# Routed experts' gate and up products: weights stationary, rows streamed, hidden values produced turned

**Profile.** The page is one execution under the profiler, slowest core; times in us unless marked ns, Lnnn a source line. Parts: engine busy times, 40 slices in busy tenths (PEclk is TensorE's granted clock), DMA queues, the critical chain, the costliest instruction groups (busy, mean ns, idle before and its releaser), DMA issues. The chain is left out here.

```text
span 822.2 us, 19613 instructions
## 1 busy us (share of the span) xinstructions
PE 754.9 (92%) x7442; PEld 497.1 (60%) x7442; DVE 520.6 (63%) x1191; ACT 489.4 (60%) x914; POOL 310.4 (38%) x480
## 2 busy tenths in 40 slices
PE   6888999999999999998789899989999999999993
PEld 4454555555555555554546455667887878878652
DVE  3347688888888888875469775754444444444353
ACT  2345677777777877774345554545555556555343
POOL 3124345555555555554201871003232232232222
PEclk9998899999999999999999999999999999999997
DMA  4333121323132332100035774412332332323321
GB/s 126 92 78 47 33 46 47 78 48 78 46 80 46 78 47 47 28 14 14 2 107 162 232 247 149 162 56 40 52 46 47 47 49 50 47 46 46 66 96 64
DMA packets 72264, 59.38 MB, mean 72 GB/s; under 512 B 43248, under 2 KB 67056, under 8 KB 72176
## 3 DMA queue, kind: packets, MB, share of 16 engines
q1 hardware_dynamic: 65024, 48.79, 23.7%
q0 software_dynamic: 7152, 9.34, 6.9%
HBM read 31.04 MB, written 18.68 MB: 60 GB/s over the span
## 5 line engine op out<-in xcount | busy, mean ns | idle before, releaser
L1405 POOL DMA_INDIRECT acc<-y_sb,xin x39 | 60.5, 1552 | 216.5 <-ACT y_sb L1473 216.5
L1726 PE MATMUL ps<-wr,xr_hi 128*128 x624 | 129.3, 299 | 0.0
L1444 ACT ACTIVATE th<-ps 128x384 f32<-128x384 f32 (+1 forms) x118 | 58.0, 491 | 109.9 <-PE ps L1726 105.0
L1726 PE MATMUL ps<-xg_hi,wsh 128*128 128x512 f16 x320 | 102.7, 383 | 4.8 <-DVE xg_lo L1591 4.8
L707 DVE TENSOR_REDUCE a_qs<-ps 128x4 f16<-128x512 f32 x128 | 84.8, 688 | 18.1 <-PE ps L968 18.0
L707 DVE TENSOR_REDUCE c_qs<-ps 128x4 f16<-128x512 f32 x128 | 84.3, 694 | 16.2 <-PE ps L968 14.9
L1726 PE MATMUL ps<-wr,xr_lo 128*128 x312 | 93.4, 299 | 0.0
L551 ACT ACTIVATE a_pt<-ps 128x512 f32<-128x512 f32 x128 | 74.8, 596 | 26.0 <-PE ps L985 23.2
L1598 DVE SCALAR_TENSOR_TENSOR th<-th,ps 128x384 f32<-128x384 f32 (+1 forms) x118 | 65.3, 553 | 34.2 <-ACT th L1444 34.1
L551 ACT ACTIVATE c_pt<-ps 128x512 f32<-128x512 f32 x128 | 69.8, 602 | 18.2 <-PE ps L985 17.6
L1685 DVE COPY ht<-ps 128x512 f16<-128x512 f16 x39 | 16.6, 425 | 93.7 <-PE ps L1805 93.7
(11 more groups left out here) (207 smaller groups left out, 1689.8 us busy)
## 6 DMA issues: line engine op xcount, KB each, us to landing
wst<-in_wx SPq DMA_DIRECT2D x30, 640.0 KB, 4.7
xs<-zero SPq DMA_DIRECT2D x13, 387.0 KB, 4.6
xin<-xs SPq DMA_DIRECT2D x39, 129.0 KB, 2.1
acc<-x_row SPq DMA_DIRECT2D x4, 512.0 KB, 4.1
x_row<-acc SPq DMA_DIRECT2D x8, 256.0 KB, 5.0
out<-x_row SPq DMA_DIRECT2D x8, 256.0 KB, 2.1
x_row<-in_x SPq DMA_DIRECT2D x1, 1536.0 KB, 8.7
wst<-in_wqkvT SPq DMA_DIRECT2D x1, 768.0 KB, 5.0
```

Source lines behind the costliest of these rows:

```text
L1405: pool.indirect_dma_start(acc, bass.IndirectOffsetOnAxis(ap=row, axis=0), y_sb[:, n % 2, :], None, compute_op=ALU.add).then_inc(f_acc, 16)
L1444: act.activation(th[:, k % 2, 0:n], gate[:, k % 2, 0:n], ACT.Silu, scale=1.0 / WSCALE).then_inc(f_th, 1)
L1726: ins = pe.matmul(o, l[x], r[y], start=(first and n == 0), stop=(last and n == m - 1), skip_group_check=not (first and last))
```

**Old kernel.**

| what | before |
|---|---|
| time, median of 3 runs | 823.73 us |
| the profiled execution's own time | 822.2 us |
| its span | 822.2 us |
| PE busy | 754.9 us (92%) |
| PEld busy (weight loads, overlap PE) | 497.1 us (60%) |
| VectorE busy | 520.6 us (63%) |
| ScalarE busy | 489.4 us (60%) |
| mean granted TensorE clock | 0.977 |
| stretch 560 to 740 us: PE busy, granted clock | all of it, 1.00 |

**Computes.**

```
logits = einsum('th,eh->te', xt, w_router); scores = sigmoid(logits)
topk_w, topk_i = top_k(scores, 2); topk_w = topk_w / sum(topk_w)
gate = silu(einsum('th,eih->tei', xt, wg))
up   = einsum('th,eih->tei', xt, wu)
expert_out = einsum('tei,ehi->teh', gate * up, wd)
out = einsum('te,teh->th', comb, expert_out)
out = out + (shared experts, same form, all tokens)
```

**Change tried.** For the 39 routed tiles, each gate and up product is now made per 128 hidden values: the 128x128 block of the weights is the stationary operand, and the 128 rows of the turned tile are streamed. The result comes out with the hidden dimension on the partitions, which is how the down product needs it; the ten transposes of a tile and the two copies behind them are left out, and ScalarE and VectorE write `ht` directly (now with two buffers, one for even and one for odd tiles).

```diff
--- before.py
+++ after.py
@@ -1240,8 +1240,7 @@
     xr_hi, xr_lo = sb("xr_hi", [P, 2, EC, P], F16), sb("xr_lo", [P, 2, EC, P], F16)
     th = sb("th", [P, 2, GT])
     ht_hi, ht_lo = sb("ht_hi", [P, 2, GT], F16), sb("ht_lo", [P, 2, GT], F16)
-    hs = sb("hs", [P, 2, I], F16)
-    ht = sb("ht", [P, IC, 2, P], F16)
+    ht = sb("ht", [P, 2, 2, I], F16)
     y_sb = sb("y_sb", [P, 2, E])
     rev, reset, tile_rows = sb("rev", [P, NE]), sb("reset", [P, BE]), sb("tile_rows", [P, T // P])
     before, tile_no = sb("before", [P, NE, NE]), sb("tile_no", [P, TILES])
@@ -1249,7 +1248,7 @@
     above, ones = sb("above", [P, P], F16), sb("ones", [P, P], F16)
 
 
-    early = [y_sb[:].rearrange("p k c -> p (k c)"), hs[:].bitcast(F32).rearrange("p k c -> p (k c)")]
+    early = [y_sb[:].rearrange("p k c -> p (k c)"), ht[:].bitcast(F32).rearrange("p k r c -> p (k r c)")]
     sg, key = sb("sg", [P, B, NE]), early[1][:, 0:BE].rearrange("p (b e) -> p b e", e=NE)
     oh = [sb("oh0", [P, B, NE]), sb("oh1", [P, B, NE])]
     top, kmax = [sb("top0", [P, B]), sb("top1", [P, B])], sb("kmax", [P, B])
@@ -1283,7 +1282,6 @@
 
     yr = ps[:, 4, 0:E]
 
-    htp = [ps[:, 5 + 2 * k, :].bitcast(F16)[:, 0:(c1 - c0) * 2 * P] for k, (c0, c1) in enumerate(HALVES)]
     xrp = ps[:, 6, 0:E]
     rank, total = ps[:, 7, 0:BE], ps[:, 7, 256:256 + BE]
 
@@ -1298,7 +1296,6 @@
     f_up = sem("f_up")
     f_th, f_hid = sem("f_th"), sem("f_hid")
     f_hhi, f_hlo = sem("f_hhi"), sem("f_hlo")
-    f_hT, f_hTin = sem("f_hT"), [sem("f_hTin0"), sem("f_hTin1")]
     f_gdown, f_gy = sem("f_gdown"), sem("f_gy")
     f_down, f_y = sem("f_down"), sem("f_y")
     f_acc = sem("f_acc")
@@ -1499,12 +1496,9 @@
                     silu(HR + 2 * n + half, half, (c1 - c0) * P)
                     if half == 0 and k < TILES - 1:
                         x_high(n + 1, k + 1)
-                    hidden_high(HR + 2 * n + half, half, hs[:, 0, c0 * P:c1 * P])
+                    hidden_high(HR + 2 * n + half, half, ht[:, n % 2, 0, c0 * P:c1 * P])
                 if n:
                     y_out(n - 1)
-                act.wait_ge(f_hT, 2 * n + 1)
-                act.activation(ht[:, 0:HALVES[0][1], :, :].rearrange("p j r n -> p (j r n)"), htp[0],
-                               ACT.Copy).then_inc(f_hTin[0], 1)
 
             x_high(0, 0)
             routed_tiles(act, unit)
@@ -1679,16 +1673,8 @@
                                   xr_hi[:, k % 2, :, :].rearrange("p c n -> p (c n)"), ALU.subtract
                                   ).then_inc(f_xlo, 1)
 
-            def second_half_in(n):
-
-                dve.wait_ge(f_hT, 2 * n + 2)
-                dve.tensor_copy(ht[:, HALVES[1][0]:, :, :].rearrange("p j r n -> p (j r n)"), htp[1]
-                                ).then_inc(f_hTin[1], 1)
-
             def unit(n, i, m, k):
-                if m or k:
-                    second_half_in(n - 1)
-                else:
+                if k == 0:
                     add_group(EG - 1)
                 for half in range(2):
                     c0, c1 = HALVES[half]
@@ -1696,11 +1682,10 @@
                     swiglu(h, half, (c1 - c0) * P)
                     if half == 0 and k < TILES - 1:
                         x_low(n + 1, k + 1)
-                    hidden_low(h, half, hs[:, 1, c0 * P:c1 * P], hs[:, 0, c0 * P:c1 * P])
+                    hidden_low(h, half, ht[:, n % 2, 1, c0 * P:c1 * P], ht[:, n % 2, 0, c0 * P:c1 * P])
 
             x_low(0, 0)
             routed_tiles(dve, unit)
-            second_half_in(TILES - 1)
             last_group()
             for k in range(LOADS * EG // NG, LOADS):
                 dve.wait_ge(c_ld[k], 16)
@@ -1789,28 +1774,19 @@
                 pe.wait_ge(f_hid, HR + 2 * n + half - 1)
                 c0, c1 = HALVES[half]
                 for dst, m in ((gate, 0), (up, 1)):
-                    ins = split_products(
-                        dst[:, half, 0:(c1 - c0) * P],
-                        [(xr_hi[:, k % 2, c, :], xr_lo[:, k % 2, c, :]) for c in range(EC)],
-                        [(w(m, 0, c * I + c0 * P, (c1 - c0) * P), w(m, 1, c * I + c0 * P, (c1 - c0) * P))
-                         for c in range(EC)])
+                    for j in range(c0, c1):
+                        ins = split_products(
+                            dst[:, half, (j - c0) * P:(j - c0 + 1) * P],
+                            [(w(m, 0, c * I + j * P, P), w(m, 1, c * I + j * P, P)) for c in range(EC)],
+                            [(xr_hi[:, k % 2, c, :], xr_lo[:, k % 2, c, :]) for c in range(EC)])
                 ins.then_inc(f_up, 1)
 
-            def h_T(n, half):
-                pe.wait_ge(f_hlo, HR + 2 * n + half + 1)
-                c0, c1 = HALVES[half]
-                for j in range(c0, c1):
-                    for r in range(2):
-                        o = (2 * (j - c0) + r) * P
-                        ins = pe.transpose(htp[half][:, o:o + P], hs[:, r, j * P:(j + 1) * P], id16[:])
-                ins.then_inc(f_hT, 1)
-
             def down(n, w):
-                for half in range(2):
-                    pe.wait_ge(f_hTin[half], n + 1)
-                if not isinstance(n, int) or n:
+                pe.wait_ge(f_hlo, HR + 2 * n + 2)
+                if n:
                     pe.wait_ge(f_y, n)
-                split_products(yr, [(ht[:, j, 0, :], ht[:, j, 1, :]) for j in range(IC)],
+                h = lambda j, r: ht[:, n % 2, r, j * P:(j + 1) * P]
+                split_products(yr, [(h(j, 0), h(j, 1)) for j in range(IC)],
                                [(w(2, 0, j * E, E), w(2, 1, j * E, E)) for j in range(IC)]).then_inc(f_down, 1)
 
             def weights_of(n):
@@ -1832,8 +1808,6 @@
                     group_down(EG - 1, HR - 1, STEPS - 1)
                 pe.wait_ge(f_xlo, n + 1)
                 tile_up(n, n, 0, w)
-                if n:
-                    h_T(n - 1, 1)
                 if n < TILES - 1:
                     x_T(n + 1)
                 tile_up(n, n, 1, w)
@@ -1843,15 +1817,11 @@
                 else:
 
                     pe.wait_ge(f_gy, 2 * EG)
-                h_T(n, 0)
                 w_last, w = w, w_next
             group_up(EG, HL, 0)
-            h_T(TILES - 1, 1)
             down(TILES - 1, w_last)
             for s in range(1, STEPS):
                 group_up(EG, HL + s, s)
-                if s == 1:
-                    pe.wait_ge(f_hTin[1], TILES)
                 group_down(EG, HL + s - 1, s - 1)
             group_down(EG, HL + STEPS - 1, STEPS - 1)
```

**Forecast.** TensorE's sequencer was expected to become the bound: 6.25 us of address computations, 0.7 read and 0.15 waits and x_T make 7.1 us a tile, +55 us over 39 tiles, less about 1 us: 878 us, range 850 to 896.

**Outcome.** Run time went up by 8.3%.

The changed kernel takes 892.21 us (median of 4 runs, 887.56 to 895.75) where the kernel before takes 823.95 us: ratio 1.0826, 95% interval 1.0771 to 1.0882. It is slower by 68 us, or 1.75 us for each of the 39 routed tiles.

The account below looks back on a forecast made before the run.

Parts of the forecast that it names:

- The array's own work falls from 5.68 to about 5.2 us a tile: Routed tiles on TensorE: ten transposes go, gate and up become 60 matmuls of 3.35 us; array work 5.68 to about 5.2 us.
- 39 x 0.48 and 1: 39 routed tiles: 0.48 us less array work each, plus about 1 us for the gone wait on the last transposes' copy.
- Fifty computations a tile instead of 26, at 0.125 us each: TensorE's sequencer, routed tiles: gate and up need 40 weight addresses, so 50 a tile; 50 x 0.125 = 6.25 us.
- The read of the expert's number blocks the sequencer for 0.7 us a tile: TensorE's sequencer, each routed tile: reading the expert's number blocks it from 642.9 until 643.6 us, 0.7 us a tile.
- The sum, 7.1 us a tile: Routed tiles: the sequencer becomes the bottleneck with 7.1 us a tile, 39 x (7.1 - 5.68) = +55 us; upper bound 7.5 us.
- waits and x_T: TensorE's sequencer, each routed tile: waits and the x_T matmuls add about 0.15 us to address computations and read.
- Costs an address computation of 46 ns: TensorE's sequencer: each distinct weight slice costs 46 ns; starts 0.12 to 0.13 us apart with one and a half matmuls between.
- The strongest way to the other side: Routed tiles: sequencer spacing can go below 0.12 us or fewer addresses are computed, array sets pace, 804 us; faster 0.11.
- The indirect DMA add bounds neither case: Whole kernel: the indirect DMA add sets the pace neither if the sequencer does nor if the array does; no size given.

**Why the prediction was right, and where its numbers were off.**

The forecast was 878 us, range 850 to 896; measured were 892.21 us. The main cause was the one named: the change turns the 24 wide matmuls of a tile's gate and up products into 60 narrow ones and their 16 weight slices into 40 blocks, each of which needs an address computed at run time. So TensorE's sequencer, until then hidden, sets the pace: with the same matmuls and the addresses computed only once, the changed kernel took 805.93 us and not 892.21 us.

- **The array's own work falls from 5.68 to about 5.2 us a tile.** Right. With addresses computed only once the changed kernel took 805.93 us and its tile 5.2 us; with constant experts, so without read and computations, 809.48 us. The kernel before with constant experts took 823.83 us. The array side of the change is thus worth 14 to 18 us; the forecast's 39 x 0.48 and 1 made 20. Removing transposes was a real gain, and was overpaid.
- **Fifty computations a tile instead of 26, at 0.125 us each.** Right in number and close in price: the trace has 50 between 702.5 and 709.0 us, 0.13 us each. With nearly all of them computed but the expert read only once the kernel took 861.01 us, so they cost 861.01 - 805.93 = 55 us, or 1.4 us a tile.
- **The read of the expert's number blocks the sequencer for 0.7 us a tile.** Right: with the read left out of each tile, and the weight blocks shifted so that their addresses still had to be computed, the steady tile fell from 7.50 to 6.80 us. The kernel took 861.01 us, 31 us less: 38 x 0.7 = 27 us for the read, and a few for the 52 addresses fewer that its last tiles computed.
- **The sum, 7.1 us a tile.** Low: 7.50 us by the trace. The term mis-sized is "waits and x_T", put at 0.15 us. The computations are 0.124 us apart in the median, so 50 of them are 6.2 us, where 6.25 were forecast, and the read is 0.7 us, as forecast. The remaining 0.6 us of a steady tile are distances between computations that are longer than 0.124 us, at waits and at every few computations besides; what makes the latter stays open. With 7.50 in place of 7.1 us the forecast's own sum would have been 894 us.
- **"Costs an address computation of 46 ns", at one and a half matmuls each.** This reading was wrong, though the sum did not rest on it. It treats the rest of the 0.125 us as the matmuls' share. Twenty more computations with not one matmul more cost 102 us, 0.13 us each; the estimate from 46 ns was 36 us. The computation owns the whole spacing: three matmuls with 0, 2 and 3 computations among them come 0.17, 0.25 and 0.37 us apart, the first being the array's limit.
- **The strongest way to the other side: the array sets the pace, 804 us, if fewer addresses are computed or their spacing can be less.** The first is what the two kernels without them did (805.93 and 809.48 us); the changed kernel as given computes all 50.
- **The indirect DMA add bounds neither case.** True for the changed kernel. In the faster kernel with constant experts TensorE's `x_T` matmuls and loads waited 7 times, 2.1 us in all, for a tile's rows, whose load waits for an earlier add: little, but not nothing.

In sum, by differences of the medians: from 823.8 us with constant experts in the kernel before, less 17.9 us for the array, plus 55.1 us for the computations, plus 31.2 us for the read and those 52 computations, to 892.2 us. These runs come from more than one chip; the kernel before took 823.95 to 825.34 us on them, so each term may be off by a microsecond or two. What inside the sequencer fills the time between the recorded 46 ns and the 0.125 us spacing was not isolated.

**What to carry to other kernels.**

Before splitting matmuls into narrower ones, count the operands whose address depends on a register: here each distinct one took 0.125 to 0.13 us of the sequencer, while a 128-column matmul with its load took 0.056 us, so cutting the register-addressed weights of a tile from 16 slices into 40 blocks moved the limit from array to sequencer. Take a sequencer instruction's price from the spacing of its starts in a burst that runs ahead of the engine, not from its recorded duration. If such narrow products are wanted, the addresses have to be computed once and reused (805.93 us when all tiles shared them), and the read of the index should have work queued ahead of it: in the kernel before, where the sequencer ran ahead, the read cost nothing that the tile's 5.68 us show. No run here tries the narrow products with a different expert in each tile and fewer computations.

**What the runs showed of the hardware.**

- An address computation is recorded as 46 ns but holds the sequencer 0.125 to 0.13 us; a matmul or weight load that merely uses a register's address is as fast as one with a constant address (0.056 us from start to start in both).
- Reading one number from SBUF into a register is recorded as 0.30 + 0.15 + 0.02 us and cost 0.7 us of time a tile where the sequencer had no lead (7.50 against 6.80 us). Where it had a lead, in the kernel before, leaving out the read and all 26 computations left the tile at 5.68 us.
- Where the sequencer sets the pace, the array's clock need not matter: with 70 computations a tile took 10.07 us at a mean granted clock of 0.87 (parts at 1.2 GHz) and 10.08 us at 1.00 (2.4 GHz).
- An idle pause made by the sequencer can carry another engine's name: 0.66 us ahead of each down product were put down to VectorE and vanished with the read.
